# Gather stage of a graph layer: products and transposes signalled at a drain behind them

## What was changed

The four products of a group and the pair of transposes no longer carry the increment themselves. A drain instruction of TensorE stands behind each product, and one behind each pair of transposes, and the increment is on the drain. The counts and all waits stay as they are.

```diff
@@ turn_window
                     for k in range(KH):
-                        last = turn(ps[:, 2 + u, k * WIN:(k + 1) * WIN], win_rows[:, u, k * P:(k + 1) * P])
-                    last.then_inc(win_turned, 1)
+                        turn(ps[:, 2 + u, k * WIN:(k + 1) * WIN], win_rows[:, u, k * P:(k + 1) * P])
+                    pe.drain().then_inc(win_turned, 1)
@@ fast
                         pe.matmul(ps[0:WIN, u, 0:D], onehot[:, u, j, 0:WIN], slots[:, s, :],
-                                  start=j == 0, stop=j == CPG - 1).then_inc(chunks_used, 1)
+                                  start=j == 0, stop=j == CPG - 1)
+                        pe.drain().then_inc(chunks_used, 1)
```

## The computation

```python
def gcn_conv(x, W, b, src, dst, n_nodes):
    ...
    norm = dinv[s] * dinv[d]
    xw = x @ W
    msg = xw[s] * norm[:, None]
    out = jax.ops.segment_sum(msg, d, num_segments=n_nodes)
    return out + b
```

## The kernel as it stood

| what | before |
|---|---|
| time, median of 3 runs | 6356.83 us (6350.8 to 6358.36) |
| profiled execution, its own time | 6355.91 us |
| its span | 6353.8 us |
| first and last gather issued | 216.5 and 5250.1 us |
| PE busy | 4358.7 us (69%) |
| POOL busy | 3440.0 us (54%) |
| DVE busy | 1870.7 us (29%) |
| ACT busy | 1191.1 us (19%) |
| DMA, mean over the span | 89 GB/s |
| clock granted to PE from 3200 to 5200 us | 0.69 of full speed |

### One profiled run, no edit

One profiled execution on the slowest core, in us unless ns is written; L12 is line 12 of the kernel. 1 busy time (PEld: TensorE's weight loads), 2 busy tenths in 40 slices (PEclk: granted clock), 3 DMA queues, 4 the chain that ended last, 5 costly groups with the idle time before them and its releaser, 6 DMA issues. The chain is left out here.

```text
span 6353.8 us, 79555 instructions
## 1 busy us (share of the span) xinstructions
PE 4358.7 (69%) x15178; PEld 2135.0 (34%) x15179; DVE 1870.7 (29%) x6864; ACT 1191.1 (19%) x2762; POOL 3440.0 (54%) x3661
## 2 busy tenths in 40 slices
PE   4566766766676666666766666666666665569999
PEld 4322222222222222232222222222222223458888
DVE  7311112121111212251122112212112126656665
ACT  5100000000000000120000000000000005645554
POOL 0466666666666666566666666666666662321111
PEclk5676666666766667766666766776676777679999
DMA  4633233323223333243332323333332322321111
GB/s 117 204 104 89 87 90 87 89 88 90 88 87 89 89 89 88 78 123 88 89 90 88 88 88 89 88 88 88 88 89 87 90 87 70 109 80 50 48 49 45
DMA packets 261856, 564.41 MB, mean 89 GB/s; under 512 B 67263, under 2 KB 136225, under 8 KB 261794
## 3 DMA queue, kind: packets, MB, share of 16 engines
q0 software_dynamic: 171264, 466.46, 25.0%
q1 hardware_dynamic: 90530, 97.27, 5.4%
HBM read 503.39 MB, written 60.09 MB: 89 GB/s over the span
## 5 line engine op out<-in xcount | busy, mean ns | idle before, releaser
L612 POOL DMA_INDIRECT ring<-messages,idx_stage x3328 | 3153.0, 947 | 1867.3 <-issue 892.1
L1637 PE MATMUL ps<-ring,onehot_mem 128*64 128x256 f32 x6656 | 2781.5, 540 | 1233.7 <-DMA ring<-messages,idx_stage 630.3
L1637 PEld LDWEIGHTS ps<-ring,onehot_mem 128*64 128x64 f32 x6656 | 941.9, 179 | 2721.2 <-DMA ring<-messages,idx_stage 1640.6
L1110 DVE TENSOR_TENSOR acc<-acc,ps 128x128 f32 x832 | 240.2, 289 | 3802.6 <-remote 1989.5
L746 ACT ACTIVATE win_rows<-ps 64x256 f32<-64x256 f32 x832 | 313.6, 378 | 2226.7 <-PE ps L1637 1108.2
L1099 DVE TENSOR_SCALAR onehot_mem<-iota_bf,tables 128x64 f32<-128x64 bf16 x3344 | 641.2, 266 | 190.9 <-issue 132.1
L1535 PE MATMUL ps<-ident,win_rows 64*128 64x64 f32 x1664 | 338.3, 296 | 419.8 <-ACT win_rows L746 348.6
L735 ACT ACTIVATE idx_stage<-tables 128x8 int32 (+1 forms) x420 | 87.7, 209 | 2310.9 <-PE ps L1637 951.1
L1535 PEld LDWEIGHTS ps<-ident,win_rows 64*128 64x128 f32 x1664 | 206.8, 174 | 915.4 <-issue 915.4
L1842 PE MATMUL ps<-acc 128*128 128x256 f32 x2048 | 466.2, 380 | 0.8 <-ACT acc L912 0.8
L671 POOL DMA_INDIRECT out_dram<-acc x128 | 129.3, 1010 | 597.7 <-DVE acc L1488 415.8
(11 more groups left out here) (257 smaller groups left out, 2117.3 us busy)
## 6 DMA issues: line engine op xcount, KB each, us to landing
ring<-messages,idx_stage POOLq DMA_INDIRECT x3328
rows_mem<-in_x_dram SPq DMA_DIRECT2D x54, 448.0 KB, 4.0
acc<-routed_rows SPq DMA_DIRECT2D x64, 264.0 KB
messages<-dinvT SPq DMA_DIRECT2D x23, 448.0 KB, 6.3
dinvT<-in_x_dram SPq DMA_DIRECT2D x22, 448.0 KB, 4.6
messages<-ring SPq DMA_DIRECT2D x19, 448.0 KB, 3.2
dinvT<-dinv_row SPq DMA_DIRECT2D x28, 224.0 KB
messages<-rows_mem SPq DMA_DIRECT2D x14, 448.0 KB, 3.2
```

The lines of the kernel that those rows point to most:

```text
L612: pool.indirect_dma_start(out=slots[:, s, :], out_offset=None, in_=t_dram[layer], in_offset=bass.IndirectOffsetOnAxis(ap=idx_stage[:, u, s ...
L1110: dve.tensor_tensor(sums(w, WIN), sums(w, WIN), ps[:, 2 + u, 0:KH * WIN].rearrange("p (k w) -> p k w", k=KH), ALU.add).then_inc(ev_fast, 1)
L1637: pe.matmul(ps[0:WIN, u, 0:D], onehot[:, u, j, 0:WIN], slots[:, s, :], start=j == 0, stop=j == CPG - 1).then_inc(chunks_used, 1)
```

## A guess before measuring

POOL's gathers were taken to set the pace. From 6357 us, 932 us of stalls came off and 620 us of drains were added, giving 6045 us; the forecast was 6080 us, range 5650 to 6600.

## Timing with the edit

Run time went up by 5.7%.

| | before | with the change |
|---|---|---|
| time, median of 8 runs each | 6354.98 us (6350.58 to 6358.36) | 6713.94 us (6705.27 to 6725.65) |
| ratio | | 1.0567 (95% interval 1.0555 to 1.0578): slower |
| span of the profiled execution | 6353.8 us | 6716.8 us |
| first to last gather issued | 216.5 to 5250.1 us | 220.1 to 5611.7 us |
| mean clock granted to TensorE | 0.717 | 0.676 |

The kernel is 359 us slower. From the first gather to the last it takes 5391.6 us instead of 5033.6, 358 us more; what follows the last gather is all but unchanged (6716.8 - 5611.7 = 1105.1 us, 6353.8 - 5250.1 = 1103.7 us before). So the whole loss lies in the two gather stages.

What follows compares the result with a forecast made beforehand.

Steps and rivals of the forecast that it cites:

- POOL's gathers set the pace at about 1.25 us each: Where the change acts, POOL's 3328 gathers, 947 ns each plus about 0.3 us of issue, need about 4150 us.
- increments come several microseconds late, all at once: Increments riding on TensorE's matmuls seem to arrive some 6 us late; ACT, DVE and POOL go on together near 3011.7 us.
- the lateness belongs to the increment's way out: If so, sending increments from an instruction behind the matmul shrinks POOL's 932 us of stalls; the sum subtracted all 932.
- a drain costs 0.15 us: Estimate for each of five drains in 832 groups on TensorE: 620 us added if all of it shows.
- The time given to TensorE for a group without drains, 5.3 us: At the slow clock, 4 x 1.11 + 0.47 + about 0.4 us, against POOL's 5.0 us, so drains are partly exposed.
- The way to the other side that was named: TensorE's matmuls complete late, stalls stay, overlap is lost, some 40% of 620 us shows: about 6600 us; chance of slower 0.37.

## Looking back

### Why the prediction was wrong

**The main cause.** A drain makes TensorE stand still until everything in front of it has been reported as ended, and that costs twice. First, products no longer run into each other: at half clock TensorE needed 4.01 us for a group of four products with its transposes before, and 5.86 us with the drains, where POOL's four gathers take 5.0 us. Second, at recurring places the report comes microseconds after the recorded end. In the kernel before, such a report only delayed an increment, and TensorE meanwhile took in the products whose rows had landed. With the drains it stands: 322 of the 3328 behind products last over 2 us, one of them 4.16 us behind a product of 0.64 us. TensorE was awaited from then on: its weight loads and products waited for landings 34 times instead of 2757.

Two runs show that the stop is the cost. With drains that carry no increment the kernel took 6744.78 us, so it is not the increment's new place. With nops in place of the drains it took 6359.64 us against 6362.28 us, so it is not the instruction. How the 359 us split between the two parts is not shown. With the transposes alone signalled at a drain, one stop a group, the loss was already 300 us: late reports alone can cost that much. With one drain for the four products of a group, and the transposes' drain kept, it was 93 us: without the three stops inside the group 266 of the 359 us were gone. With half of each product left out 258 us stayed (6344.83 us without the drains, 6602.70 us with them). But the late reports were not the same in these runs. By the traces' records, drains that ended over 1 us after the recorded end of the matmul in front did so by 676 us together with the change, by 1977 us with the transposes' drain alone, by 1194 us with one drain for four products, and by 1329 us with the halved products.

**That POOL's gathers set the pace at about 1.25 us each: right for before, and given up by the change.** Gathers kept their 946 ns, but POOL's idle time before them rose from 1867.3 to 2231.3 us, as much as the loss.

**That increments come several microseconds late, all at once: right as a reading.** From the recorded end of a window's fourth product to ACT's copy of it 2.99 us passed on average (over 832 windows, by the trace's records), and 0.46 us with the change. The signals did become prompt, but no time was won. The prediction did not ask at what spacing the burst came. In the kernel before (start, length, engine, line, operation, idle before):

```profile
3006.13 2.07 PE L1637 MATMUL ps<-ring,onehot_mem 128*64 128x256 f32 x4
...
3008.46 0.65 PE L1637 MATMUL ps<-ring,onehot_mem 128*64 128x256 f32 x2 [0.26 <-issue]
...
3009.66 0.65 PE L1637 MATMUL ps<-ring,onehot_mem 128*64 128x256 f32 x2 [0.56 <-DMA ring<-messages,idx_stage]
...
3012.19 0.38 ACT L746 ACTIVATE win_rows<-ps 64x256 f32<-64x256 f32 x1
```

ACT copies two windows, 0.49 us apart, whose fourth products are recorded 4.5 us apart. By the trace's semaphore records, seven products were counted between 3011.45 and 3011.76 us, 0.04 to 0.08 us apart. Products cannot have ended at such a pace, as four that run into each other took 3.67 us at half clock. By these figures they had ended one by one before, and it was the report of their ends that was held back.

**That the lateness belongs to the increment's way out, so that the stalls of 932 us shrink: this step failed.** POOL had stood idle 932 us until TensorE's products and something that the trace does not identify, and the sum took all of it off. With the change no product and no transpose carries an increment, and still drains last 4 us where nothing long stands in front; POOL's waits for TensorE's drains were 1016 us. So an instruction behind the matmul does not escape the lateness: the drain waits for the late report too, and often longer. Where the drains stood and the increments were left on the products, the increment of 202 products with a drain over 2 us behind them came 1.73 us late in the median, and in 145 of these the drain ended 0.7 to 2.1 us later still. The delay had not been taken away; it had been moved from a signal to the engine. The Trainium skill's page PSUM — Partial Sum Buffer (Engine vs sequencer instructions) says that an increment on a matmul fires when the instruction completes, and that a drain waits until the engine is fully idle. By this rule a drain cannot speak before the increment would, and only the drain stops the engine; the trace agrees, with no drain of those 202 ahead of its product's increment.

**That a drain costs 0.15 us: less than half of what it was.** At half clock four products run into each other in 3.67 us before and take 4.65 to 4.67 us with drains between them, 0.33 us for each of the three drains inside. Over a whole group it was 1.85 us for five drains, 0.37 us each. The time given to TensorE for a group without drains, 5.3 us, was too high, as it counted four products one after the other at 1.11 us; 4.01 us were measured. By luck the two errors nearly cancel: 5.3 + 5 x 0.15 = 6.05 us, against 5.86 measured. The Trainium skill's page TensorE: Matmul & The Clock Gate (Part 2: What happens when you issue a matmul) says that the emptying of one matmul overlaps the filling of the next; a drain between them gives that up, and 0.33 us is its price here.

**The way to the other side that was named, that matmuls complete late, a drain waits just as long and TensorE loses its overlap, is what happened, but for one point:** the burst shows late reports and not late work. It was priced at 6600 us; 6713.94 us were measured, beyond the range's end. Its price took only two fifths of 620 us for lost overlap, and nothing for the late ends that now stop TensorE as well as POOL.

**What stays open.** Why these reports come late was not found. Not TensorE's branches back: with its inner loops written out the kernel took 6359.30 us, and POOL waited for it as before. Not the products' length, nor a change of the clock: in the changed kernel with half of each product left out, 420 of the 423 drains over 2 us that do not stand behind the dense layer began and ended at half the granted clock. Nor was it settled why the transposes' drain alone costs 300 us, and the same drain with one more behind the four products 93 us. The loops of the other engines were not tried.

### What to carry to other kernels

A late signal can mean that the signal is slow or that the work is. A drain does not tell the two apart where it waits for the same late report; the spacing of the signals can, as seven counts within 0.31 us cannot be the ends of seven products. Put into the kernel, the drain turns a delay that others could bear into a stop of the engine. Before a drain goes behind every matmul, ask what the engine takes in during the time the drain would stand: here it was the slack by which TensorE followed the gathers. The cost of drains does not follow from their count: 832 behind the transposes cost 300 us, and 3328 behind the products 251 us.

### What the runs showed of the hardware that was not expected

Matmuls recorded with 0.64 us were reported as ended up to 4 us later, at places that recur, and no engine's record says why. Without drains the held reports come out together: of the 2552 counts of products on record in the kernel before, 953 follow the one before them by less than 0.15 us, most by 0.04 us; with the drains none of 2445 does. VectorE's queue is slow in the same stretches. Its register instructions behind the one-hots, in the view of line L1107 of the kernel before, over 200 us (count, shortest / median / longest in ns):

```profile
L1107 DVEq FUSED_REGOPS  x42: 13/190/1385, 2909.2 to 3098.6; - x42
...
L1107 DVEq SEQ_ASSERT  x34: 6/23/701, 2909.4 to 3098.8; - x34
```

and in the stretch from 3004 to 3010 us, where counts of TensorE were held until 3011.45 us:

```profile
L1107 DVEq FUSED_REGOPS  x1: 1385/1385/1385, 3004.4 to 3004.4; - x1
L1107 DVEq SEQ_ASSERT  x1: 701/701/701, 3006.5 to 3006.5; - x1
```

The assert took 701 ns instead of 23, the register operation 1385 instead of 190. With the change, 285 of the 337 register instructions of VectorE over 0.5 us between the first and the last drain lie in the 233 late drains without the dense layer in front, which cover 15% of that time; POOL's register instructions took no longer there. Whether the two have one source was not tried.

The granted clock says little about the time where TensorE has slack: the kernel with half of each product left out ran at 0.599 on average and took 6344.83 us, the full one beside it at 0.71 to 0.72 and took 6352.01 us.
